# Reordering the residual update, the normalisation and the row-square work in two feed-forward phases of a six-phase transformer kernel

**Profile.** The page is one execution under the profiler, slowest core; times in us unless marked ns, Lnnn a source line. Parts: engine busy times, 40 slices in busy tenths (PEclk is TensorE's granted clock), DMA queues, the critical chain, the costliest instruction groups (busy, mean ns, idle before and its releaser), DMA issues. The chain is left out here.

```text
span 1706.9 us, 32660 instructions
## 1 busy us (share of the span) xinstructions
PE 1543.6 (90%) x13324; PEld 967.3 (57%) x13324; DVE 1236.7 (72%) x1739; ACT 961.6 (56%) x1915; POOL 187.6 (11%) x263
## 2 busy tenths in 40 slices
PE   2798788989999999998999698999999999998997
PEld 0687654444434444887788586444444443356887
DVE  7766457888898861675688785688788988325897
ACT  5454334757768887464444222466587687854442
POOL 0243000000000000265000042000000000000000
PEclk9998968999999999999999897698899999999999
DMA  5001969000000000200100184920000000020000
GB/s 212 25 0 16 183 150 128 25 14 25 14 14 14 2 2 2 74 1 1 38 1 1 28 166 140 124 42 22 12 12 22 12 2 2 2 75 1 1 26 25
DMA packets 37877, 70.61 MB, mean 41 GB/s; under 512 B 5426, under 2 KB 13234, under 8 KB 36660
## 3 DMA queue, kind: packets, MB, share of 16 engines
q1 hardware_dynamic: 37732, 68.58, 18.0%
HBM read 48.90 MB, written 22.15 MB: 42 GB/s over the span
## 5 line engine op out<-in xcount | busy, mean ns | idle before, releaser
L1208 DVE TENSOR_REDUCE l_att_maxima<-psum 128x2 f32<-128x1024 f32 (+3 forms) x640 | 665.1, 1063 | 146.4 <-PE psum L1106 138.6
L1300 ACT ACTIVATE l_att_probs<-psum 128x512 f32<-128x512 f32 (+3 forms) x1280 | 604.8, 531 | 248.7 <-PE psum L1134 225.9
L1151 PE MATMUL psum<-l_att_probs,l_att_v 128*17 128x256 f32 (+2 forms) x4608 | 358.8, 384 | 1.2 <-ACT l_att_o L1307 0.7
L1134 PE MATMUL psum<-l_att_qt,l_kt 51*128 51x512 f32 (+6 forms) x1280 | 330.0, 465 | 7.5 <-ACT l_att_probs L1300 7.5
L1106 PE MATMUL psum<-l_kt,l_att_qt 59*128 59x512 f32 (+7 forms) x1280 | 289.8, 430 | 5.1 <-DVE l_att_maxima L1208 3.1
L1134 PEld LDWEIGHTS psum<-l_att_qt,l_kt 59*128 59x128 f32 (+1 forms) x1280 | 143.3, 192 | 169.2 <-ACT l_att_probs L1300 152.3
L1151 PEld LDWEIGHTS psum<-l_att_probs,l_att_v 128*17 128x17 f32 x4608 | 78.9, 96 | 148.3 <-issue 98.3
L1106 PEld LDWEIGHTS psum<-l_kt,l_att_qt 59*128 59x128 f32 (+1 forms) x1280 | 141.9, 204 | 19.2 <-DVE l_att_maxima L1208 17.5
L358 PE MATMUL psum<-xh,w_ternary 128*128 128x512 f32 x256 | 104.1, 406 | 20.6 <-PEq L165 16.3
L358 PE MATMUL psum<-xh,wgu_h 128*128 128x512 f32 x256 | 104.8, 409 | 13.5 <-DVE xl L156 5.0
L1103 PE MATMUL psum<-tri 64*128 64x128 bf16 x1024 | 90.5, 240 | 24.2 <-DVE l_att_maxima L1208 17.1
(11 more groups left out here) (203 smaller groups left out, 2480.0 us busy)
## 6 DMA issues: line engine op xcount, KB each, us to landing
l_kt<-qk_scratch SPq DMA_DIRECT2D x48, 256.0 KB, 10.3
qk_scratch<-l_att_kv_parts SPq DMA_DIRECT2D x22, 512.0 KB, 8.6
l_att_qt<-qk_scratch SPq DMA_DIRECT2D x168, 64.0 KB
qk_scratch<-y SPq DMA_DIRECT2D x10, 512.0 KB, 13.7
set_raw<-in_w_gu SPq DMA_DIRECT2D x2, 1024.0 KB, 6.9
y<-in_w_gu SPq DMA_DIRECT2D x1, 2048.0 KB, 9.7
raw_down<-in_w_dn SPq DMA_DIRECT2D x2, 1024.0 KB, 12.0
y<-in_rope SPq DMA_DIRECT2D x8, 256.0 KB, 6.5
```

Of the source, the lines that this page charges most:

```text
L1134: e.matmul(g.ps[:, i % SB, off:BLK], g.kt[rows_of(x), hp, kt * P:(kt + 1) * P], qt[rows_of(x), hp, off:BLK], start=u >= TPB, stop=True, sk ...
L1151: ins = e.matmul(g.ps[h * VW:h * VW + HD + 1, OB, lo:hi], g.v[:, kt, STEPS[st][1] * HG + h, :], pr[:, un % PB, h, lo:hi], start=u == 0 and ...
L1208: e.tensor_reduce(mp[:, st % 2, 2 * p:2 * p + 2, t, c], g.ps[:, bank:bank + 2, 0:w], AX.X, ALU.max).then_inc(s.mx, 1)
L1300: e.activation(pr[:, un % PB, h, off:BLK], g.ps[:, i % SB, off:BLK], ACT.Exp, scale=HD ** -0.5).then_inc(s.ex, 1)
```

**Starting point.**

- Time, median of three runs: 1716.04 us (1708.73 to 1730.02)
- Time of the profiled execution: 1708.73 us
- Span of the profiled execution: 1706.9 us
- Mean granted TensorE clock: 0.945 of full speed
- Busy: TensorE matmul: 1543.6 us, 90%
- Busy: VectorE: 1236.7 us, 72%
- Busy: ScalarE: 961.6 us, 56%
- Busy: GpSimd: 187.6 us, 11%

**Reference program.**

```python
def _L0_ffn_ref(x, w_gate_up, w_proj):          # the two phases the change touches
    gu = jnp.einsum('bsd,hd->bsh', x, ternary_quant(w_gate_up))
    gate, up = jnp.split(gu, 2, axis=-1)          # 1024 hidden values each
    h = jax.nn.silu(gate) * up
    hn = rms_norm(h)
    return jnp.einsum('bsh,dh->bsd', hn, ternary_quant(w_proj))
...
x = x + 0.5 * _L0_ffn_ref(_layernorm(x, axis=-1), ...)    # ffn0a
x = x + _L0_attn_ref(_layernorm(x, axis=-1), ...)         # 16 heads, ALiBi, causal
x = x + 0.5 * _L0_ffn_ref(_layernorm(x, axis=-1), ...)    # ffn0b
x = x + 0.5 * _L1_ffn_ref(_layernorm(x, axis=-1), ...)    # ffn1a, 2:4 sparse
x = x + _L1_attn_ref(_layernorm(x, axis=-1), ...)         # RoPE, causal
x = x + 0.5 * _L1_ffn_ref(_layernorm(x, axis=-1), ...)    # ffn1b
```

**Modification.** In the ternary phases VectorE normalises the next block's input after chunk 3's `lo` (was: at chunk 2, ahead of `mean_squares`), and updates the residual at chunk 6 (was: chunk 4). On GpSimd, `inverse(b - 1)` moves from behind the first of a block's sums of squares to behind its first three, and in ffn0b also behind four pieces of `split_low`.

```diff
@@ vector engine, body(b), for c in range(NCH)
-                        if c == 2:
-                            if feeds(b):
-                                dve_normalise(e, g, s, b + 1, following(b))
-                            if not is_first(b):
-                                mean_squares(b - 1)
-                        if c == 4 and not is_first(b):
+                        if c == 2 and not is_first(b):
+                            mean_squares(b - 1)
+                        if c == 6 and not is_first(b):
                             residual(b - 1)
...
                         dve_stats(e, g, s, b + 1, following(b))
                         if not ternary:
                             shifts(b)
+                    if ternary and feeds(b) and c == 3:
+                        dve_normalise(e, g, s, b + 1, following(b))
@@ gpsimd
-            def sum_squares(b, u, chunks):
-                for i in chunks:
+            def sum_squares(b, u):
+                for i in range(1, GCH):
...
                 if ternary:
-                    sum_squares(b, 0, range(1, 2))
+                    sum_squares(b, 0)
+                    if split and not is_first(b):
+                        split_low(b, range(GCH))
                     if not is_first(b):
                         inverse(b - 1)
-                    sum_squares(b, 0, range(2, GCH))
-                    if split and not is_first(b):
-                        split_low(b, range(GCH))
-                    sum_squares(b, 1, range(1, GCH))
+                    sum_squares(b, 1)
                     if split and not is_first(b):
                         split_low(b, range(GCH, NCH))
```

**After the run.** New time over old: 1.0137, so slower.

The changed kernel took 1732.96 us (median of 11 runs, 1724.62 to 1747.18); the kernel before, on the same chip, 1712.73 us (median of 11, 1695.14 to 1731.67). The ratio is 1.0137, 95% interval 1.0097 to 1.0178: slower, by something between 17 and 30 us. Each kernel's eleven runs form a group of seven shorter and one of four longer ones, and between like groups the medians differ by 19.6 and 15.2 us.

The account below looks back on a forecast made before the run. TensorE was taken to bound the two ternary phases; waits of 6 us in ffn0a and 10 us in ffn0b took 1716 to 1732 us, less perhaps a microsecond per phase. Predicted 1731 us, between 1718 and 1743 us.

Parts of the forecast that it names:

- VectorE is nearly full behind chunk 3, so the residual ends near 98 to 99 us: ffn0a: VectorE's eight chunk operations from 88.91 us, normalisation and residual end near 98, or 99 beside busy GpSimd.
- So TensorE waits about 2 us in each of blocks 1 to 3: ffn0a: TensorE waits for the late residual ahead of the down projection, about 2 us per block, 6 us altogether.
- The forecast's own ends of that queue, 98 and 99 us: ffn0a, VectorE's queue through the residual: near 98 with normalisation at 2.35 us, 99 with 3.38 us beside busy GpSimd.
- In ffn0b GpSimd's chain sets the wait, 3.3 us per block: ffn0b: inverse behind four weight pieces frees banks near 745.4, down projection due 742.02; 3.3 us in three blocks, 10 us.
- Nothing later had slack to give them back: Both ternary phases: waits lie on TensorE's own path and stay in the total, 16 us in all.
- A microsecond less in block 0 of each phase: Block 0 of each ternary phase: perhaps a microsecond less, as chunk 3's multiply no longer waits for the normalisation.
- Forecast 6 + 10 = 16 us: TensorE's added waits in blocks 1 to 3: 6 us in ffn0a plus 10 us in ffn0b.
- The strongest way to the other side: Residual done in time, only block 0's earlier multiply counts, some 1.6 us per phase: 1713 us; no separate chance given.

**Why the prediction was right, and where it was off.**

**The main cause.** The kernel got slower, 1732.96 us against 1712.73 us (ratio 1.0137, interval 1.0097 to 1.0178), because VectorE's queue now reaches the work for which TensorE waits too late, and TensorE has no slack inside these two phases. The moved normalisation is the larger part of what VectorE's queue costs: at full clock it made a mid-phase block 2.6 us longer in ffn0a and 3.0 us in ffn0b when moved alone, the residual moved alone 1.3 and 1.8 us, the whole change 2.7 us in ffn0a. In ffn0b GpSimd's late inverse is a second cause: without the normalisation's move it still made a wait of 3.36 us. The two phases together became 16.9 us longer with the whole change, 5.2 us with the residual moved alone and 20.1 us with the normalisation moved alone, about 4 us of the last being the clock, which fell in ffn0a's block 1 and for longer in ffn0b's last block. The prediction said 1731 us, from waits of 16 us on TensorE's own path; the direction and the size hold.

**VectorE is nearly full behind chunk 3, so the residual ends near 98 to 99 us: held.** In ffn0a's block 1 of the changed kernel it ended at 97.84 us, in a block that lies 0.94 us earlier than before, so at 98.78 us on the forecast's scale. The normalisation took 3.42 us there, as feared. Of its four pieces two took 0.40 us each and two 1.39 and 1.46 us. The first of the long ones started at 89.18 us, while a GpSimd sum ran from 88.97 to 90.42 us, and ended 0.15 us after that sum; the other ran beside the next sum (90.83 to 92.12 us). Before, the normalisation met one such sum (2.35 us in all), now two. The Trainium skill, page SBUF — State Buffer, section SBUF: two separate sides, says that a VectorE operation in a mode that uses two ports and a GpSimd operation share one port pair, which whichever starts first holds alone for its whole instruction. The trace agrees for the first long piece; the second and its sum began within 0.1 us of each other.

**"So TensorE waits about 2 us in each of blocks 1 to 3", said of ffn0a: this term was mis-sized.** A mid-phase block became 2.7 us longer and the last one 0.55 us. The path was right: the down projection started 2.6 us late, because the residual ended when VectorE's full queue let it. The forecast's own ends of that queue, 98 and 99 us, against a down projection due at 96.32 us, stand for 1.7 and 2.7 us, and it took the lower side; the slower normalisation came. What it did not see is where the delay shows: TensorE took 0.67 us of the 2.6 already ahead of the transposes, which also wait for chunk 4's multiply, now behind the normalisation, and 0.33 us ahead of chunk 7's gate and up products, which wait for chunk 5's; 1.58 us were left for the down projection. These are shares of one delay and add nothing to it. They matter where the residual is early: with the normalisation alone moved, the down projection waited for nothing and the products waited 1.60 us.

**In ffn0b GpSimd's chain sets the wait, 3.3 us per block: near in length, half right in cause.** The waits, from start to start, came to 3.6 us per block: 1.1 us ahead of the transposes, 0.3 us ahead of chunk 7's products and 2.1 us ahead of the down projection. The inverse and VectorE's low part of chunk 5, behind which the residual stands, end at the same time, 750.88 us. With the inverse put back early the last wait shrank only from 1.96 to 1.72 us; with the normalisation put back instead, GpSimd alone made one wait of 3.36 us (3.5 us from start to start), as much as all three pieces. Either chain suffices for nearly the whole delay, so neither can be called the cause by itself.

**Missing: the clock.** Nothing in the prediction had the granted clock in it. In the changed kernel it fell to 1.2 GHz behind ffn0b's waits and stretched the 32 matmuls of the down projection from 3.91 to 5.38 us in block 1. Ffn0b's blocks 1 and 2 became 5.1 us longer and not 3.3: about 3.6 us of waits and 1.5 us of clock. When the change ran again, only one of the two blocks had the fall, so this part comes by chance. The Trainium skill, page TensorE: Matmul & The Clock Gate, section A second HAM failure mode: psum-queue depth-cycling, tells of a bf16 kernel in which short idle times between groups of matmuls make the clock go back and forth. The trace agrees in part: idle times of 0.93 and 1.96 us preceded a fall in three of four such blocks, those of 0.50 and 1.41 us in ffn0a in none of eight.

**"Nothing later had slack to give them back": this step failed.** The last block gave most of its wait back. Before, TensorE idled 2.2 us ahead of the last block's sums of squares in each phase, waiting for the other engines to finish the block; after, 0.4 us in ffn0a and nothing in ffn0b. Ffn0a's stretch from block 3's `rstd` to the last residual grew by 0.55 us only (28.4 to 28.95 us), though its down projection waited 1.33 us. In ffn0b the last block grew by 1.6 us (27.85 to 29.4 us), with a wait of 2.99 us. Its down projection met a fall of the clock too, but so did the tail of the same block before (0.50 between 801 and 804 us), so that is no extra cost. With the normalisation moved alone the gap ahead of the squares stayed (2.2 us), as there TensorE waits ahead of chunk 7's products, which holds up the other engines' tail as well: one reason why this part of the change cost more than the whole.

**A microsecond less in block 0 of each phase: did not come.** The products' 1.65 us of waiting became 1.42 us of the transposes' (they need the same normalisation), and the period of block 0 went from 21.63 to 21.73 us.

**Why the sum came out.** Forecast 6 + 10 = 16 us, measured in the phases 4.9 + 12.0 = 16.9 us. In part this is luck. Ffn0a's blocks lost 2.7, 2.7 and 0.55 us instead of 2 each, and its start was 1.1 us shorter by a clock that rose sooner; ffn0b's lost 5.1, 5.2 and 1.6 us instead of 3.3 each. The mid-phase terms were too small, by the clock above all, the tail was missing with the other sign, and they nearly cancel. The strongest way to the other side, 1713 us because the residual is done in time, did not come: that needs VectorE to be through at 96.32 us, and on that scale it was at 98.78 us.

**What stays open.** The ratio of all runs, 1.0137, is 23.5 us; the phases show 16.9 us in the profiled pair and 15.3 us when the change ran again. The rest lies inside its interval (from 17 us) or in phases whose code is the same. The stretch from ffn1a to ffn1b took 740.8 to 761.8 us over eight profiled executions, with no line changed in it. Whether the change alters how often the long ones come, these runs don't tell. Not run either was the late inverse alone, with the residual and the normalisation in their old places.

**What to carry to other kernels.**

When an engine off the critical path has a gap, the gap is the place for its own housekeeping; work moved out of it into a full stretch removes nothing and can reach the bounding engine with most of its length (here 2.6 of 3.4 us), though the engine was busy for only 72% of the whole time. Before moving one operation, list everything the bounding engine takes from that queue until the next gap, not only the consumer of the moved one: here three consumers stood within 5 us, and the two moves, made one at a time, made different ones late. Don't add up their waits as separate costs: in one full queue they are shares of one delay, and the end of the queue sets its size. Price a wait on TensorE from start to start, add what the clock may lose behind it, and look for a gap at the end of the phase that gives part of it back.

**What the runs showed of the hardware.**

The granted clock fell behind waits of a few microseconds, but not each time. Two waits of 3.36 and 3.35 us in one execution: one followed by over 3 us at 1.2 GHz and one not. 0.93 and 1.96 us of idle per block, over two executions of one kernel: it fell in three of four blocks. 0.93 and 1.72 us: in none of two. 0.93 and 1.60 us: in none of two, though 0.51 and 1.60 us, in another phase of that kernel, saw it fall in one of two. 0.50 and 1.41 us: in none of eight (four executions, two blocks each). In ffn0b's last block it fell each time the down projection had waited 2 to 3 us (2.99 us twice, 1.99 and 3.15 us), and once behind 1.67 us ahead of chunk 7's products. The fall came between the end of the wait and 1.4 us later: in the changed kernel's block 1 the wait was over at 752.84 us and the clock fell at 753.9, in the kernel with the normalisation moved alone it fell at 96.2 us, as the wait ended (96.27 us).

Some of VectorE's operations took longer beside one of GpSimd's: a piece of the normalisation took 0.40 us alone and up to 1.46 us beside a GpSimd sum, and a low part 1.2 us beside GpSimd's weight pieces instead of 0.69 us.

The Trainium skill, page TensorE: Matmul & The Clock Gate, section What's actually happening, says that the unit watching activity runs free and is not restarted by the kernel; the waits of equal length with different outcomes above agree with that.
